# Normalizing the later token blocks on ScalarE instead of VectorE in a Mamba2 + Hadamard-FFN layer

## The diff under test

For blocks 2, 3 and 4 (4, 4 and 2 tiles of 128 tokens) the normalization moves from VectorE's `tensor_scalar` (subtract the mean, multiply by rstd) to ScalarE's Identity activation with scale = rstd and bias = -mean * rstd. VectorE makes the bias for all tiles of the block in one small instruction where it normalized before, at the end of block b. In ScalarE's stream the tiles stand behind the silu of the block's first six tiles, at i = 9, ahead of the next block's dt copy. Blocks 0 and 1 are normalized by VectorE as before.

```diff
+        shift = sb("minus_mean_rstd", [P, TB // P])
...
+        shift_ready = sem("shift_ready")
...
         def _(act):
...
+            def apply(b):
+                act.wait_ge(shift_ready, b - 1)
+                for i in range(ALL[b] // P):
+                    v = un[b % 2][:, i, :]
+                    nc.scalar.activation(v, v, ACT.Identity, scale=rs[:, i:i + 1], bias=shift[:, i:i + 1]).then_inc(xn_done, 1)
+
...
                     take_rotated(b, i)
                     if i == 9:
                         silu(b, C_B, SPLIT)
+                        if b + 2 <= NBK:
+                            apply(b + 2)
...
         def _(dve):
...
                         conv(b, 4)
                         weights_to_end(b)
                         if b + 2 <= NBK:
-                            apply(b + 2)
+                            n = ALL[b + 2] // P
+                            dve.wait_ge(rs_ready, b + 3)
+                            dve.wait_ge(xn_done, sum(ALL[:b + 2]) // P)
+                            nc.vector.scalar_tensor_tensor(shift[:, 0:n], mv[:, 0:n, 0], -1.0, rs[:, 0:n], ALU.mult, ALU.mult)\
+                                .then_inc(shift_ready, 1)
```

## The computation

```python
x = u
x = x + mixer(_layernorm(x))      # (x - mean) / sqrt(var + 1e-5), over 512 channels
x = x + ffn(_layernorm(x))

def mixer(u):
    zxbcdt = u @ in_proj_w.T
    z, xBC, dt_raw = split(zxbcdt)                 # 1024, 1024 + 2*128, 64
    xBC = silu(causal_conv4(xBC) + conv_b)
    x, B, C = split(xBC)
    dt = softplus(dt_raw + dt_bias)
    y = chunked_scan(x, dt, -exp(A_log), B, C) + x * D
    yg = y * silu(z)
    return (yg * rsqrt(mean(yg * yg) + 1e-5) * norm_weight) @ out_proj_w.T

def ffn(x):    # fwht: normalized Walsh-Hadamard transform; the scales cancel
    x = fwht(x * SU_ug)
    h = silu(x @ W_gate.T * s_gate) * (x @ W_up.T * s_up)
    return (fwht(h * SU_dp) @ W_down.T) * s_down
```

## Baseline

| | us |
|---|---|
| median of 3 runs (382.47 to 383.92) | 382.64 |
| the profiled execution | 380.55 |
| its span, slowest core (6) | 378.7 |
| spans of the eight cores | 369.8 to 378.7 |
| busy: TensorE matmul | 327.9 (87%) |
| busy: VectorE | 260.3 (69%) |
| busy: ScalarE | 194.3 (51%) |
| busy: GpSimd | 130.4 (34%) |

### One profiled run, no edit

How to read it: one execution, slowest core, us unless ns; L and a number is a source line. 1 busy time by engine, 2 the same in 40 slices (tenths; PEclk the granted TensorE clock), 3 DMA queues, 4 the chain that set the end, 5 groups by cost and what they waited for, 6 DMA issues and landing times. The chain is left out here.

```text
span 378.7 us, 6065 instructions; the slowest of 8 cores (369.8 to 378.7 us)
## 1 busy us (share of the span) xinstructions
PE 327.9 (87%) x2168; PEld 261.3 (69%) x2168; DVE 260.3 (69%) x465; ACT 194.3 (51%) x366; POOL 130.4 (34%) x179
## 2 busy tenths in 40 slices
PE   1558799999999999999967989876678799999994
PEld 1557577776777677777745865443553799999993
DVE  2559996899889956997997725977627456444424
ACT  2455555349544484339832636533536476655541
POOL 4357342213130223114733523311013166555530
PEclk9969999999999999999998996988899899999999
DMA  6992311040000091004300142000698446553201
GB/s 188 300 311 83 112 17 14 0 168 0 1 2 0 14 270 50 3 0 72 41 0 0 23 135 104 10 0 3 193 314 319 146 142 201 188 172 107 57 0 55
DMA packets 21157, 36.11 MB, mean 95 GB/s; under 512 B 4488, under 2 KB 6280, under 8 KB 20616
## 3 DMA queue, kind: packets, MB, share of 16 engines
q1 hardware_dynamic: 19016, 34.42, 29.0%
q0 software_dynamic: 2112, 1.31, 2.7%
HBM read 32.12 MB, written 4.92 MB: 98 GB/s over the span
## 5 line engine op out<-in xcount | busy, mean ns | idle before, releaser
L1032 PE MATMUL pj<-xt_hi,w_hi 128*128 128x256 f32 (+4 forms) x240 | 90.6, 378 | 11.4 <-ACT dt_heads L638 6.0
L1034 PE MATMUL pj<-xt_hi,w_lo 128*128 128x256 f32 (+4 forms) x240 | 82.2, 343 | 0.0
L1033 PE MATMUL pj<-xt_lo,w_hi 128*128 128x256 f32 (+4 forms) x240 | 82.0, 342 | 0.0
L1032 PEld LDWEIGHTS pj<-xt_hi,w_hi 128*128 128x128 f32 (+1 forms) x240 | 45.8, 191 | 22.1 <-issue 11.0
L600 ACT ACTIVATE raw<-pj 128x512 f32<-128x512 f32 (+1 forms) x46 | 23.4, 509 | 62.6 <-PE pj L1034 62.3
L1033 PEld LDWEIGHTS pj<-xt_lo,w_hi 128*128 128x128 f32 (+1 forms) x240 | 46.0, 192 | 8.2 <-issue 3.7
L1034 PEld LDWEIGHTS pj<-xt_hi,w_lo 128*128 128x128 f32 (+1 forms) x240 | 45.8, 191 | 5.8
L794 DVE SCALAR_TENSOR_TENSOR even_blocks<-raw,scan_vectors,even_blocks 128x256 f32<-128x256 f32 (+1 forms) x84 | 47.6, 629 | 0.1
L794 DVE SCALAR_TENSOR_TENSOR odd_blocks<-raw,scan_vectors,odd_blocks 128x512 f32<-128x512 f32 x54 | 38.3, 771 | 0.1
L1628 PE MATMUL gu_ps<-xt_hi,gu_w_hi 128*128 128x256 f32 x128 | 36.2, 283 | 0.9 <-DVE xt_lo L1545 0.9
L1630 PE MATMUL gu_ps<-xt_hi,gu_w_lo 128*128 128x256 f32 x128 | 36.2, 283 | 0.0
(11 more groups left out here) (224 smaller groups left out, 695.7 us busy)
## 6 DMA issues: line engine op xcount, KB each, us to landing
gu_w_raw<-in_w_gate SPq DMA_DIRECT2D x16, 256.0 KB, 3.9
gu_w_raw<-in_w_up SPq DMA_DIRECT2D x16, 256.0 KB, 4.2
dn_w_raw<-rotated_dram SPq DMA_DIRECT2D x16, 256.0 KB, 2.8
u_tiles<-in_u SPq DMA_DIRECT2D x3, 1024.0 KB, 9.5
odd_blocks<-in_w_in SPq DMA_DIRECT2D x10, 256.0 KB, 10.3
odd_blocks<-in_w_out SPq DMA_DIRECT2D x2, 1024.0 KB, 6.6
odd_blocks<-in_w_down SPq DMA_DIRECT2D x8, 256.0 KB, 7.2
rotated_dram<-odd_blocks SPq DMA_DIRECT2D x8, 256.0 KB, 2.9
```

The source lines that it names most:

```text
L1032: nc.tensor.matmul(dst, w_hi[:, n, k, 0:m], hi[:, k], start=(k == 0), stop=False)
L1033: nc.tensor.matmul(dst, w_hi[:, n, k, 0:m], lo[:, k], start=False, stop=False)
L1034: ins = nc.tensor.matmul(dst, w_lo[:, n, k, 0:m], hi[:, k], start=False, stop=(k == KD - 1))
```

## Expected

TensorE, busy throughout at full clock, was taken to bound the kernel; delays of its third product at block ends, 5.1, 4.8 and 1.1 us, sum to 11.0 us. Expected 393.6 us, between 389.5 and 397.5; slower 0.94.

## Measured

Slower: a run takes 3.6% more time than it did.

| | before | after |
|---|---|---|
| median, us | 382.56 | 396.32 (396.12 to 397.51) |
| after / before | | 1.036, 95% interval 1.0325 to 1.0394 |
| span of the slowest core in the profile, us | 378.7 | 394.6 |
| busy, us: TensorE / VectorE / ScalarE | 327.9 / 260.3 / 194.3 | 334.2 / 256.2 / 201.1 |

The median before is of four executions: the three of the table ahead and one of 381.16 us. In some executions the cores of one die run at a lower clock and the time is some per cent longer; every ratio and profile here is of executions without that.

The account below looks back on a forecast made before the run.

Parts of the forecast that it names:

- The bank is the path: Third product of a block can't begin before ScalarE's dt copy frees its PSUM bank; 0.27 us to spare ending block 1.
- Delays of 5.1 + 4.8 + 1.1 = 11.0 us at the ends of blocks 1, 0 and 2: At three block ends, the dt copy frees the bank late; the lost times sum to 11.0 us on TensorE's path.
- The wait for the bias and the tiles both delay the copy: End of block 1: ScalarE waits until about 93.4, normalizes four tiles at about 0.65 us each, frees the bank at 96.6.
- The saving of VectorE is off the path: In the blocks, the 5 us VectorE saves are not on TensorE's path; VectorE waits for TensorE's rows early in each block.
- its rival: Bank free by another route, or VectorE pacing the blocks: its 5.4 us would count, about 378 us; faster 0.03.
- The clock: At TensorE's gaps: a gap of 5 us might lower its clock for a while, costing more; no size given.

## Looking back

### Why the prediction was right, and which term it left out

The cause of the 13.8 us: ScalarE works in order, and the change puts a wait for VectorE and 7 us of tiles ahead of ScalarE's copy of dt, which frees the PSUM bank of TensorE's third product of a block. TensorE waits 10.3 us for that copy, where before, in the same blocks, it never waited for it. Behind the two long waits its clock fell to half speed, which cost 4.2 us more on core 0.

- **The bank is the path: right.** The prediction said that the third product can't start before the dt copy and that TensorE, busy throughout from 52 to 86 us, can't make up for it. In the changed kernel TensorE's three waits between 44 and 180 us for the dt copy sum to 10.3 us (4.48, 4.68 and 1.16). With the same tiles moved behind the block change the wait for the dt copy was gone and the kernel took 391.6 us in place of 396.3, each of the eight cores being faster over the first two block changes; TensorE then waited 6.5 us for the normalized tokens.
- **Delays of 5.1 + 4.8 + 1.1 = 11.0 us at the ends of blocks 1, 0 and 2: nearly right.** The delays were 5.24, 5.04 and 1.30 us, 11.6 us. What was short is the pace of a tile, estimated as 0.65 us from an activation out of PSUM; a tile took 0.797 us and the next began 0.71 us behind it. The Trainium skill ("ScalarE: Activation LUTs", What ACT_TABLE_LOAD costs) gives an activation with immediates as 186 ns + 0.833 ns a column, 93 ns more for each per-partition operand, and an overlap of 93 ns: an estimate by it is 798 ns for 512 columns with two such operands, one every 705 ns. The trace agrees.
- **The wait for the bias and the tiles both delay the copy: right.** With the wait for VectorE alone, and no tiles, the kernel took 385.8 us (3.2 more); with the tiles alone, and no wait, 388.2 us (5.6 more). Together they cost 13.8 us, more than the 8.8 us of their sum: at the end of block 0 the dt copy had ended at 47.89 us for a product that started at 50.23, so 2.3 us of either alone cost nothing there, and only both together brought waits long enough to slow the clock for most of the product at both changes.
- **The saving of VectorE is off the path: right.** With as many VectorE passes added to the changed kernel as it had saved, 1.91 us at the end of block 1, its ratio to the kernel before was 1.0371 (1.0299 to 1.0444) against 1.036, and VectorE still idled 6.21 us there. The 5.4 us that the prediction set down for this saving in its rival was too much: the passes took 2.02 + 1.91 + 1.00 = 4.93 us.
- **The clock: named, but not in the sum. This is the term that was mis-sized.** The prediction said that a gap of 5 us might lower TensorE's clock, but its sum has nothing for it. The forecast of 393.6 us was 2.7 us below the measured 396.3 us, which lies in the range because the range was wide enough, not because it was worked out with this term. Behind both long waits the granted clock was 0.50, the 1.2 GHz level, and the product took 5.19 and 4.89 us where one at full clock takes 2.95: 4.2 us on core 0. With 18 useless matmuls in each of the two waits the clock stayed at 1.00 and the kernel took 392.3 us, 4 us less; the intervals of the two times just overlap, but over the first two block changes every core was faster, by 2.6 us between the medians. The Trainium skill ("TensorE: Matmul & The Clock Gate", Part 1) says that an idle array falls to half rate and that activity releases it; the trace agrees.

Does this account for all of the 13.8 us? Take, at each of the three block changes, the time from TensorE's first matmul of the dt product to its dt transposes. On core 0 it is 16.21, 16.47 and 10.18 us after and 9.29, 9.60 and 8.78 us before: 15.2 us more. (The 11.6 and 4.2 us above sum to 15.8, as they count some 0.3 us twice at each of the first two changes.) Each core compared with itself, it is 13.0 to 15.9 us more, with a median of 14.0, and the median of the times moved by 13.8. Cores 4 to 7 lost less than cores 0, 1 and 3. Their first wait was 3.6 to 3.7 us long in place of 4.5, and the clock was lower for less long: from 96 to 110 us cores 6 and 7 were granted 0.88, cores 0 and 3 0.76. The cores' spans spread over 9 us before and 6 us after, for the most part in the stage of their own tokens, which the change doesn't touch.

### What to carry to other kernels

Before work is moved to an engine with a low busy share, look at what stands behind the new place in that engine's stream, and whether it frees a bank or buffer that the bottleneck needs next: here the copy behind the place had 2.3 us to spare at the end of block 0, 0.27 us at the end of block 1 and 0.16 us at the end of block 2 (135.44 + 0.58 against a product at 136.18). ScalarE was 51% busy over the span, but 96% at the end of block 1, from 85 to 95 us. The row gives the busy times of TensorE, its weight loads, VectorE, ScalarE and GpSimd; ScalarE has 9.58 of 10 us, and VectorE and TensorE are as full:

```profile
85.00:95.00 10.00, 10.00 (x42) 6.67 (x41) 9.93 (x21) 9.58 (x11) 2.99 (x6) 1.00 0.01 2
```

A wait that comes with the moved work counts like the work. Where the bottleneck is TensorE, reckon that behind an idle time of two microseconds and more the next product may run at half clock; here that was 4.2 us on core 0, and the runs with useless matmuls put it at 2.6 to 4 us of the 13.8.

### What the runs showed of the hardware

The length of a gap alone does not tell whether TensorE's clock falls. In one execution of the kernel with the moved tiles two waits of 2.64 us each differed: behind the first, at 56.66 us, matmuls of 512 columns lasted 0.39 us, behind the second, at 100.80 us, 0.63 us. On cores 4 and 5 of that execution it was the other way round. Over all cores of the six profiled executions that have such waits in front of a product or of the transposes of tokens, between 46 and 170 us, none of the 55 waits of 1.1 to 1.8 us was followed by matmuls at half clock, 7 of the 8 waits of 2.0 us were, 11 of the 16 of 2.6 us, and all 32 of 3.5 to 4.7 us. The Trainium skill ("TensorE: Matmul & The Clock Gate", Part 1) says that the monitor's window is free-running, so that the moment of a change depends on where in it the activity falls; two equal gaps with different outcomes agree with that, and no run here shows the window itself.
